# Layer 0 attention in four column tiles: sums from a matmul with ones, scaling without transposes, a probability ring of 12

## The chip, the cores and the metric

One Trainium2 chip, eight cores, one program on all of them. Two cores share a sequence (batch of 4, 1024 tokens, width 128); in layer 0 both compute the whole sequence, in layer 1 each takes every other tile of queries. The metric is the device time in microseconds of the slowest core. The kernel is written engine by engine: TensorE (PE), VectorE (DVE), ScalarE (ACT), GpSimd (POOL) and the DMA queue of SyncE (SP) each run a list of steps in a fixed order and wait for each other through semaphores.

## What is computed

Two transformer layers with post-norm. Cut to what matters here, layer 0's attention:

```python
q = (x @ wq).reshape(B, T, 2, 4, 128)          # 2 key/value heads, 4 query heads on each
k_lat = (x @ wk_down).reshape(B, T, 2, 32)
v_lat = (x @ wv_down).reshape(B, T, 2, 32)
k = einsum('bkhl,ld->bkhd', k_lat, wk_up)
v = einsum('bkhl,ld->bkhd', v_lat, wv_up)
probs = softmax(where(causal, q . k * 128 ** -0.5, lowest))
y = einsum('bhrqk,bkhd->bqhrd', probs, v).reshape(B, T, 1024)
x = layernorm(x + y @ wo)
```

Behind it come an int8 matmul with a norm, an attention of 16 heads of width 8 with a norm, and an MLP with ternary weights and a norm. The kernel stays in the 32 latent columns: `wv_up` is folded into `wo`, so probabilities times `v_lat` is all that layer 0's values step makes.

## The kernel before, in words

**Groups.** Work is cut into pairs of token tiles, c = 0 to 3, of 256 queries each. A group of layer 0 is one pair and one key/value head g, with its four query heads: 8 groups, G = 0 to 7. Layer 1 has 4 groups, G = 8 to 11. For a group, `max` steps (lines 782 to 800 on PE, 1229 to 1246 on DVE) make scores with queries on the partitions and reduce them to row maxima; `split` and round `X` turn the maxima into two rows that a DMA puts under the queries. `exp` steps make the scores again, keys on the partitions, with the maximum already subtracted by the matmul (line 816); ScalarE takes the exponential into one of ten slots of `probs` (line 848, `PROBS_RING`), and POOL zeroes what the mask forbids (line 957).

**Values.** `values` steps (lines 748 to 766, 817 to 830) go in batches of two exp steps, the last batch of a layer 0 group having a third, the diagonal one. In layer 0 a step holds two heads by 256 queries, 512 columns. Its weights are `V0[:, i, g, :]`, 64 columns: 32 of latent values, one column of ones, which makes the row sums, and 31 of zeros. The two steps of a batch stand in two column tiles, at partitions 0 and 64 of `ps_acc`. A float32 matmul appears as two records. The diagonal step (`u is None`) takes the second 128 queries of all four heads, two heads to a tile (line 761). Layer 1's values (line 756) use four column tiles of 32 partitions, one for each head, 128 columns each.

**After a group.** `take` (line 855) copies `ps_acc` to `OT`, 128x512, with ScalarE. Round `F` (line 687) transposes it in four 128-column pieces into a `ps_pt` bank; DVE takes the reciprocal of the row sums (line 1106, eight per partition) and multiplies (line 1108, two products of 128x128) into `act0`. Round `A` (line 692), once for each pair of groups, transposes `act0` back, four pieces, and ScalarE copies that to `aT0` (line 836). Round `Y` (line 698) multiplies with `wvo`; the residual, norm, int8 matmul and the queries and keys of layer 1 follow (`Y` to `heads` in `TAIL0`). `take` of a group waits until `F` of the group two before is done, since `OT` has two places.

**What sets the order.** `engine_orders` (lines 273 to 386) plans all engine lists at once from the costs in `COST` and `stages`, the dependencies in `needs_of`, and due times shifted by `BONUS` and `EARLY`. Rounds share two `ps_pt` banks, score matmuls for maxima three `ps_s` banks, exp scores two `ps_st` banks; `ps_acc` is one bank. `KEEP_WARM` puts bfloat16 matmuls of 512 columns with no use (line 780) ahead of some rounds. DVE's list holds the maxima of both layers, F's scaling, the norms' statistics and the quantization, in one line.

Of the kernel before, what the change touches and what calls it, by code (L numbers as in the profile page):

```python
# [29 lines left out]
P = 128  # L30
# [95 lines left out]
ST_RING, S_RING, ACC_RING, PT_RING, PROBS_RING, NM_RING = 2, 3, 1, 2, 10, 4  # L126
# [5 lines left out]
TAIL0 = (("round", "A"), ("round", "Y"), ("part", "norm1"), ("round", "QX"), ("round", "FF"), ("part", "norm2"), ("round", "XT"),  # L132
# [13 lines left out]
def mlp_slots(first):  # L146
# [6 lines left out]
CHAIN = {"exp": 650, "values": 400, "max": 700}  # L153
# [8 lines left out]
    "F 11": 3, "Z 3": 1, "XT3 3": 10, "H (3, 0)": 1, "O 3": 2, "A1 1": 4, "XT3 0": 2, "Y 0": 4, "A1 3": 1, "H (3, 1)": 1, "XT3 1": 2,  # L162
    "X 4": 5, "FF 0": 1,
# [3 lines left out]
    "V": (('pe', 1200), ('act', 480)), "WVO": (('pe', 590), ('dve', 330)), "RHS": (('pe', 60), ('dve', 195)),  # L167
# [46 lines left out]
def needs_of(step):  # L214
# [39 lines left out]
    if name == "gelu":  # L254
# [5 lines left out]
        "F": lambda: [(("take", arg), 0)], "A": lambda: [r("F", KV0 * arg + 1)], "Y": lambda: [r("A", arg), r("WVO")], "norm1": lambda: [r("Y", arg)],  # L260
# [12 lines left out]
def engine_orders():  # L273
# [9 lines left out]
    chains += [[(("take", G), ("round", "F", G))[k] for G in range(len(GROUPS)) for k in range(2)]]  # L283
# [107 lines left out]
    "X": 40000, "F": 60000, "ternary": 40000, "XT": 0, "Z": -100000, "split": 60000, "WVO": 10000, "abs": 5000, "V1": 5000, "norm1": -20000,  # L391
# [933 lines left out]
```

## Time and profile before

| | |
|---|---|
| time, median of 3 runs | 238.07 us (237.89 to 238.64) |
| the profiled execution | 238.16 us |
| its span, slowest core | 236.0 us |
| spans of the eight cores | 232.9 to 236.0 us |
| granted TensorE clock, mean of each core | 0.991 to 1.000 |
| instructions | 4846: PE 1557 matmuls and as many weight loads, DVE 571, ACT 242, POOL 132 |

All rows below are of that one execution on its slowest core. "Busy" counts the time in which an engine had an instruction under way; matmuls are pipelined and their ends are modelled, so the start of the next record tells more than the end of one. PE is the matmul side of TensorE, PEld its weight loads, which run ahead of and beside matmuls. A line number such as L764 is that of the kernel.

### The profile page before, as it was taken

To read this page: it belongs to the slowest core of one execution; us is meant where nothing else is said; L and a number is where in the kernel's file an instruction comes from. 1 tells how busy PE (TensorE), PEld (TensorE's weight loads), DVE (VectorE), ACT (ScalarE), POOL (GpSimd) and SP (SyncE) were. 2 spreads that over 40 slices of the span, in tenths; PEclk is the share of its full clock that TensorE was granted. 3 is DMA by queue.
4 is the path that set the end of the run, shared out by engine and by line. 5 is a ranking of instruction groups with operands and counts; after the bars stand their busy time and mean duration, and the time that the engine had idled before them with its cause. 6 is when DMAs were issued, how large, how long until landed. Compare 5 with 4: busy or idle time off the path is not lost.

```text
span 236.0 us, 4846 instructions; the slowest of 8 cores (232.9 to 236.0 us)
## 1 busy us (share of the span) xinstructions
PE 219.0 (93%) x1557; PEld 128.1 (54%) x1557; DVE 170.0 (72%) x571; ACT 124.2 (53%) x242; POOL 76.9 (33%) x132
## 2 busy tenths in 40 slices
PE   7898799999999998899899999999899999999892
PEld 4465365655585343483374438567556666554641
DVE  0289998879789999789879849999529886310531
ACT  2233637555146454255545426765486867778720
POOL 8300202031515399925332323325631101130331
PEclk9999999999999999999999999999999999999998
DMA  6920039330000223000232123000023200000000
GB/s 127 315 48 3 0 86 290 96 81 4 1 3 0 60 78 78 1 3 1 67 78 65 40 64 83 22 0 3 3 75 78 55 2 3 3 3 0 21 16 11
DMA packets 9928, 11.59 MB, mean 49 GB/s; under 512 B 2466, under 2 KB 7458, under 8 KB 9762
## 3 DMA queue, kind: packets, MB, share of 16 engines
q1 hardware_dynamic: 9808, 11.06, 17.7%
q0 software_dynamic: 96, 0.23, 0.5%
q8 instruction: 13, 0.21, 0.4%
q14 instruction: 11, 0.09, 0.1%
HBM read 4.59 MB, written 0.26 MB: 21 GB/s over the span
## 4 chain that ended last, share of the span: by engine, by line
PE 67%; DVE 14%; issue 7%; POOL 7%; ACT 3%; POOLq 0%; DVEq 0%; ACTq 0%
PE ps_st L816 14%; PE ps_s L800 13%; PE ps_acc L756 9%; PE ps_acc L764 8%; DVE scratch L1243 4%; PE ps_pt L780 3%; PE ps_pt L687 2%; PE ps_pt L717 2%; PE ps_st L770 2%; PE ps_pt L661 1%; PE ps_pt L739 1%; POOL tern L1016 1%; POOL tern L1018 1%; PE ps_pt L650 1%; PE ps_pt L713 1%
## 5 line engine op out<-in xcount | busy, mean ns | idle before, releaser
L848 ACT ACTIVATE probs<-ps_st 128x512 f32<-128x512 f32 x152 | 85.2, 597 | 50.6 <-PE ps_st L816 50.0
L1243 DVE CUSTOM_DVE_ANT_0 scratch<-ps_s,causal 128x256 bf16<-128x256 f32 (+3 forms) x128 | 63.4, 517 | 7.6 <-PE ps_s L800 6.3
L957 POOL TENSOR_SCALAR_AFFINE_SELECT probs<-probs 128x512 f32<-128x512 f32 (+1 forms) x40 | 21.7, 544 | 102.2 <-ACT probs L848 101.5
L1246 DVE TENSOR_REDUCE mx<-ps_s 128x1 f32<-128x512 f32 x64 | 43.9, 686 | 9.3 <-PE ps_s L800 8.6
L800 PE MATMUL ps_s<-KT,queries 96*128 96x512 f32 (+2 forms) x96 | 33.5, 412 | 1.7 <-DVE mx L1243 1.1
L816 PE MATMUL ps_st<-queries,KF 102*128 102x512 f32 x80 | 33.2, 450 | 1.9 <-ACT probs L848 1.9
L764 PE MATMUL ps_acc<-probs,V 128*64 128x512 f32 x128 | 34.3, 616 | 0.5 <-DVE qr L1088 0.4
L800 PE MATMUL ps_s<-KF,queries 100*128 100x512 f32 (+1 forms) x96 | 31.2, 389 | 0.0
L816 PE MATMUL ps_st<-queries,KT 98*128 98x512 f32 x72 | 27.1, 415 | 0.7 <-DMA queries<-mrow 0.5
L800 PEld LDWEIGHTS ps_s<-KT,queries 96*128 96x128 f32 x96 | 16.9, 191 | 16.1 <-DVE mx L1246 6.3
L756 PE MATMUL ps_acc<-probs,V 128*9 128x128 f32 x640 | 24.8, 274 | 0.0
L800 PEld LDWEIGHTS ps_s<-KF,queries 100*128 100x128 f32 x96 | 16.6, 189 | 9.4 <-DVE mx L1243 4.0
L816 PEld LDWEIGHTS ps_st<-queries,KF 102*128 102x128 f32 x80 | 14.6, 190 | 10.0 <-ACT probs L848 6.5
L756 PEld LDWEIGHTS ps_acc<-probs,V 128*9 128x9 f32 x640 | 13.6, 90 | 10.8 <-issue 7.1
L816 PEld LDWEIGHTS ps_st<-queries,KT 98*128 98x128 f32 x72 | 12.9, 189 | 6.4 <-ACT probs L848 4.7
L855 ACT ACTIVATE OT<-ps_acc 128x512 f32<-128x512 f32 x12 | 7.1, 595 | 11.5 <-PE ps_acc L761 9.6
L981 POOL TENSOR_SCALAR var<-mv 128x2 f32<-128x2 f32 (+1 forms) x16 | 3.8, 238 | 25.7 <-DVE mv L1050 25.5
L764 PEld LDWEIGHTS ps_acc<-probs,V 128*64 128x64 f32 x128 | 6.5, 134 | 9.6 <-issue 8.4
L982 POOL TENSOR_TENSOR rstd<-var,minus_half 128x2 f32<-128x2 f32 (+1 forms) x16 | 10.2, 637 | 1.3
L1243 DVE DVE_READ_ACCUMULATOR2_ANT mx<- 128x1 f32 x128 | 10.6, 82 | 0.1
L661 PE MATMUL ps_pt<-xT,QHLm 128*96 128x256 f32 x32 | 10.0, 448 | 0.5 <-DVE queries L1084 0.3
L780 PE MATMUL ps_pt<-causal,ident_b 128*128 128x512 bf16 x37 | 10.2, 381 | 0.1
(149 smaller groups left out, 278.5 us busy)
## 6 DMA issues: line engine op xcount, KB each, us to landing
queries<-QHLm SPq DMA_DIRECT2D x48, 64.0 KB, 2.0
queries<-QHL SPq DMA_DIRECT2D x24, 64.0 KB, 2.1
KF<-QHL SPq DMA_DIRECT2D x48, 32.0 KB, 1.9
rope<-rope_in SPq DMA_DIRECT2D x1, 1024.0 KB, 10.2
packB<-packB_in SPq DMA_DIRECT2D x1, 965.0 KB, 7.4
xT<-xT_in SPq DMA_DIRECT2D x2, 256.0 KB, 6.4
xr<-xr_in SPq DMA_DIRECT2D x1, 512.0 KB, 12.7
packB<-packB_in SPq DMA_DIRECT2D x1, 512.0 KB, 6.3
```

The lines of the kernel that those rows point to most:

```text
L661: last = pe.matmul(pt[0:SPLIT_ROWS, col(k, PAIR)], wq3[:, g, 2 * jp + k, :], xT[:, PAIR * c:PAIR * c + PAIR], start=True, stop=True)
L756: last = pe.matmul(acc[BLOCK * j:BLOCK * j + HD1 + 1, P * u:P * u + P], V1[:, i, HU * u + j, :], pr[:, P * j:P * j + P], start=(u == 0 and ...
L764: last = pe.matmul(acc[64 * u:64 * u + 64, :], V0[:, i, g, :], pr, start=(i == 0), stop=False, skip_group_check=True, tile_position=(0, 64 ...
L780: pe.matmul(bank(*a)[:, :], ident_b[:, :], causal0[:, 0:256].bitcast(BF16), start=True, stop=True)
L800: pe.matmul(ps_s[m % S_RING][:, 0:wide], q, k, start=True, stop=True).then_inc(s_full, 1)
L816: pe.matmul(out[:, :], k, q, start=True, stop=True).then_inc(st_full, 1)
L848: act.activation(probs[:, e % PROBS_RING, :], ps_st[e % ST_RING][:, :], ACT.Exp, scale=SCALE[GROUPS[E_STEPS[e][0]][0]]).then_inc(st_free, 1)
L855: act.activation(OT[:, G % 2, :], ps_acc[G % ACC_RING][:, :], ACT.Copy).then_inc(acc_free, 1)
L957: return pool.affine_select(out=view, in_=view, compare_op=ALU.is_ge, fill=0.0, base=0, pattern=[[0, heads], [1, P]], channel_multiplier=-1)
L982: pool.tensor_tensor(rstd[:, k, 0:tiles], var[:, k, 0:tiles], minus_half[:, 0:tiles], ALU.pow).then_inc(rstd_ready, 1)
L1243: dve.tensor_tensor_reduce(out=scratch[:, m % 2, 0:w], in0=src, in1=(causal0, causal1)[l][:, 512 - w:512], scale=1.0, scalar=LOWEST, op0=A ...
L1246: dve.reduce_max(dst, src, axis=AX.X).then_inc(s_free, 1)
```

## The change

Layer 0's values get four column tiles of 32 partitions, one for each query head, as layer 1 has them. `V0` keeps its 32 latent columns only. Each step is multiplied twice: by the values into columns 0 to 255 of `ps_acc`, and by 32 columns of ones into columns 256 to 511, so each head's row sums stand on the same 32 partitions as its values, once for each of them. The group leaves the accumulator with head and latent column on the partitions and queries along the row, which is what round `Y` reads. So DVE takes the reciprocal of the sums in `OT`, 128x256, and multiplies 128x256 into `aT0` (step `scale`); rounds `F` of layer 0, round `A`, the copy behind it and `act0` go. `take` of a group waits for `scale` of the group two before. The `probs` ring grows to 12. The memsets of `V0` go. The tables `KEEP_WARM`, `COST`, `BONUS` and `EARLY` change; `Y` no longer waits for `A`.

```diff
-ST_RING, S_RING, ACC_RING, PT_RING, PROBS_RING, NM_RING = 2, 3, 1, 2, 10, 4
+ST_RING, S_RING, ACC_RING, PT_RING, PROBS_RING, NM_RING = 2, 3, 1, 2, 12, 4
...
-TAIL0 = (("round", "A"), ("round", "Y"), ("part", "norm1"), ...
+TAIL0 = (("round", "Y"), ("part", "norm1"), ...
...
 KEEP_WARM = {
-    "F 11": 3, "Z 3": 1, "XT3 3": 10, "H (3, 0)": 1, "O 3": 2, "A1 1": 4, "XT3 0": 2, "Y 0": 4, "A1 3": 1, "H (3, 1)": 1, "XT3 1": 2,
-    "X 4": 5, "FF 0": 1,
+    "F 11": 3, "Z 3": 1, "XT3 3": 10, "H (3, 0)": 1, "Y 0": 4, "H (3, 1)": 1, "XT3 1": 2, "X 4": 5, "FF 0": 1, "KS 3": 1, "FF 2": 1, "O 0": 2,
+    "A1 1": 6, "F 9": 2,
 }
...
-    "A": (('pe', 430), ('act', 480)), "Y": (('pe', 870), ('dve', 1150), ('pool', 910)), "QX": (('pe', 110), ('act', 270)),
+    "scale": (('dve', 780),), "Y": (('pe', 870), ('dve', 1150), ('pool', 910)), "QX": (('pe', 110), ('act', 270)),
...
-        "F": lambda: [(("take", arg), 0)], "A": lambda: [r("F", KV0 * arg + 1)], "Y": lambda: [r("A", arg), r("WVO")], "norm1": lambda: [r("Y", arg)],
+        "F": lambda: [(("take", arg), 0)], "scale": lambda: [(("take", arg), 0)] + ([r("Y", arg // KV0 - 2)] if arg >= 2 * KV0 else []),
+        "Y": lambda: [p("scale", KV0 * arg + 1), r("WVO")], "norm1": lambda: [r("Y", arg)],
...
 BONUS = {
-    "X": 40000, "F": 60000, "ternary": 40000, "XT": 0, "Z": -100000, "split": 60000, "WVO": 10000, "abs": 5000, "V1": 5000, "norm1": -20000,
+    "X": 40000, "F": 60000, "ternary": 60000, "XT": 0, "Z": -100000, "split": 60000, "WVO": 10000, "abs": 5000, "V1": 60000, "norm1": -20000,
...
-                elif name == "A":
-                    for g in range(KV0):
-                        pe.wait_ge(*freed("F", KV0 * arg + g))
-                        for t in range(2):
-                            last = pe.transpose(pt[:, col(2 * g + t)], act0[:, arg % 2, t, g, :], ident[:, :])
                 elif name == "Y":
-                    pe.wait_ge(*freed("A", arg))
+                    pe.wait_ge(scaled, KV0 * arg + KV0)
...
-                elif u is None:
-                    for jp in range(2):
-                        out = acc[64 * jp:64 * jp + 64, :].rearrange("p (j n) -> p j n", j=2)[:, :, P:PAIR]
-                        last = pe.matmul(out, V0[:, i, g, :], pr[:, PAIR * jp:PAIR * jp + PAIR].rearrange("p (j n) -> p j n", j=2),
-                                         start=False, stop=True, skip_group_check=True, tile_position=(0, 64 * jp))
                 else:
-                    last = pe.matmul(acc[64 * u:64 * u + 64, :], V0[:, i, g, :], pr, start=(i == 0), stop=False, skip_group_check=True,
-                                     tile_position=(0, 64 * u))
+
+                    w = V0[:, i, g, :] if weights is None else weights
+                    n0, n, heads = (P, P, range(REP)) if u is None else (0, PAIR, (2 * u, 2 * u + 1))
+                    for k, j in enumerate(heads):
+                        last = pe.matmul(acc[BLOCK * j:BLOCK * j + LAT, at + n0:at + n0 + n], w, pr[:, n * k:n * k + n],
+                                         start=(u is not None and i == 0 and at == 0), stop=(u is None), skip_group_check=True,
+                                         tile_position=(0, BLOCK * j))
...
                     for e in batch:
                         last = values(e)
+                    if GROUPS[G][0] == 0:
+                        for e in batch:
+                            last = values(e, ones[:, 0:LAT], PAIR)
...
                     if G >= 2:
-                        act.wait_ge(*full("F", G - 2))
+                        act.wait_ge(*(full("F", G - 2) if G - 2 >= NG0 else (scaled, G - 1)))
...
+                elif name == "scale":
+                    l, c, g = GROUPS[arg]
+                    sums = OT[:, arg % 2, PAIR:]
+                    dve.wait_ge(acc_free, arg + 1)
+                    then(dve.reciprocal(sums, sums))
+                    dve.tensor_tensor(aT0[:, c % 2, g, :, :].rearrange("p t n -> p (t n)"), OT[:, arg % 2, 0:PAIR], sums, ALU.mult).then_inc(scaled, 1)
```

Besides `scale`, these costs of the planner change: V 1200/480 to 1080/384, RHS 195 to 156, F on PE 430 to 344, QS 335 to 368, hi 370 to 462, heads 1000 to 600, ternary 1500 to 1875 ns, and the lag of `exp` in `CHAIN` from 650 to 600. `BONUS` also moves V1, norm2, norm3, lo, XT3, hi and A1's neighbours, and `EARLY` gets seven more entries (QS 3, ternary (0, 0), exp 3, norm2 0, rot 2, XT 1, Q (0, 0)).

## Rows read from the trace of the kernel before

**Rows 1.** The page: span, and busy us (share) and instructions of each engine.
```profile
span 236.0 us, 4846 instructions; the slowest of 8 cores (232.9 to 236.0 us)
...
PE 219.0 (93%) x1557; PEld 128.1 (54%) x1557; DVE 170.0 (72%) x571; ACT 124.2 (53%) x242; POOL 76.9 (33%) x132
```

**Rows 2.** 40 to 145 us: busy of PE, PEld, DVE, ACT, POOL; clock, DMA share, GB/s.
```profile
40.00:145.00 105.00, 101.03 (x512) 55.18 (x510) 89.99 (x307) 51.33 (x103) 43.45 (x61) 1.00 0.18 46
```

**Rows 3.** Waits of VectorE, 40 to 145 us: us, times, longest.
```profile
DVE mx L1246 <- PE ps_s L800: 4.4, 3, 2.7
DVE packA L1140 <- PE ps_pt L717: 2.8, 3, 2.2
DVE scratch L1243 <- PE ps_s L800: 2.2, 5, 0.8
DVE r L1119 <- PE ps_pt L698: 1.1, 1, 1.1
DVE rsum L1106 <- PE ps_pt L687: 0.7, 2, 0.5
DVE xq L1124 <- PE ps_pt L707: 0.5, 1, 0.5
```

**Rows 4.** Waits of TensorE's weight loads, 40 to 145 us.
```profile
PEld ps_s L800 <- DVE mx L1243: 7.2, 15, 1.7
PEld ps_s L800 <- DVE mx L1246: 6.3, 11, 0.8
```

**Rows 5.** Timeline of TensorE, 40 to 50 us: start, length of merged records, what.
```profile
41.14 1.08 PE L764 MATMUL ps_acc<-probs,V 128*64 128x512 f32 x4 [0.36 <-DVE qr L1088]
42.02 0.63 PE L761 MATMUL ps_acc<-probs,V 128*64 128x256 f32 x4
42.59 0.66 PE L687 MATMUL ps_pt<-ident,OT 128*128 128x128 f32 x4
43.00 0.83 PE L800 MATMUL ps_s<-KT,queries 96*128 96x512 f32 x3
...
47.04 1.04 PE L780 MATMUL ps_pt<-causal,ident_b 128*128 128x512 bf16 x4
47.91 1.05 PE L698 MATMUL ps_pt<-wvo,aT 128*128 128x128 f32 x8
```

**Rows 6.** Timeline of TensorE, 144 to 154 us: a batch of layer 1's values and its successor.
```profile
148.91 0.62 PE L756 MATMUL ps_acc<-probs,V 128*9 128x128 f32 x16
149.47 0.62 PE L800 MATMUL ps_s<-KF,queries 100*128 100x256 f32 x2
```

**Rows 7.** Timeline of VectorE, 42.5 to 45.5 us: round F of the first two groups.
```profile
43.28 0.21 DVE L1106 RECIPROCAL rsum<-ps_pt 128x8 f32<-128x8 f32 x1 [0.55 <-PE ps_pt L687]
43.52 0.49 DVE L1108 TENSOR_TENSOR act<-ps_pt,rsum 128x128 f32<-128x128 f32 x2
43.93 0.68 DVE L1246 TENSOR_REDUCE mx<-ps_s 128x1 f32<-128x512 f32 x1
44.52 0.20 DVE L1106 RECIPROCAL rsum<-ps_pt 128x8 f32<-128x8 f32 x1
```

**Rows 8.** Groups of VectorE by form: shapes, count, busy us, mean ns, idle before.
```profile
L1246 DVE TENSOR_REDUCE mx<-ps_s 128x1 f32<-128x512 f32 x64 | 43.9, 686 | 9.3 <-PE ps_s L800 8.6
...
L1124 DVE TENSOR_TENSOR xq<-ps_pt,rsb 128x256 f32<-128x256 f32 x4 | 1.7, 418 | 0.5 <-PE ps_pt L707 0.5
...
L1106 DVE RECIPROCAL rsum<-ps_pt 128x8 f32<-128x8 f32 x8 | 1.6, 200 | 0.7 <-PE ps_pt L687 0.7
L1111 DVE RECIPROCAL rsum<-ps_pt 128x16 f32<-128x16 f32 x4 | 1.0, 256 | 1.3 <-PE ps_pt L687 1.2
...
L1175 DVE TENSOR_REDUCE nms<-mx 128x16 fp32r<-128x16 f32 x2 | 0.3, 159 | 0.0
```

**Rows 9.** Timeline of all engines from 73.2 us: GpSimd and VectorE.
```profile
73.34 2.16 POOL L1007 TENSOR_TENSOR QHLm<-QHL,packB 128x512 fp32r<-128x512 f32 x2 [0.55 <-DVE QHL L1204]
73.45 0.95 DVE L1176 TENSOR_TENSOR nms<-nm,nms 128x8 fp32r<-128x8 f32 x1
```

More of the change, by code:

```diff
@@ L123, in batch_of @@
     return next(k for k, (b, u0, n) in enumerate(BATCHES) if b == G and u0 <= u < u0 + n)
[L126 removed]
+ST_RING, S_RING, ACC_RING, PT_RING, PROBS_RING, NM_RING = 2, 3, 1, 2, 12, 4
 DIRECT = 2
[L132 removed]
+TAIL0 = (("round", "Y"), ("part", "norm1"), ("round", "QX"), ("round", "FF"), ("part", "norm2"), ("round", "XT"),
          ("round", "KS"), ("round", "QS"), ("round", "V1"), ("part", "own"), ("part", "rot"), ("part", "hi"), ("part", "lo"), ("part", "heads_hi"), ("part", "heads"))
@@ L152 @@
 HANDOFF = 200
-CHAIN = {"exp": 650, "values": 400, "max": 700}
+CHAIN = {"exp": 600, "values": 400, "max": 700}
 LANDS = {"WQ": 3900, "K": 4600, "V": 8000, "WVO": 15000, "rhs": 15000, "QD": 4600, "Q": 4600}
@@ L239, in needs_of @@
         G = a[0]
-        return [(("values", VALUES_OF[LAST_E[G]]), 0)] + ([r("F", G - 2)] if G >= 2 else [])
+        return [(("values", VALUES_OF[LAST_E[G]]), 0)] + ([r("F", G - 2) if G - 2 >= NG0 else p("scale", G - 2)] if G >= 2 else [])
     name, arg = a
@@ L282, in engine_orders @@
     chains += [[("move", "QS", (s, u)) for u in range(UNITS1)] for s in range(PAIRS)] + [[("move", "out", s)] for s in range(PAIRS)]
-    chains += [[(("take", G), ("round", "F", G))[k] for G in range(len(GROUPS)) for k in range(2)]]
+    chains += [[(("take", G), ("part", "scale", G) if G < NG0 else ("round", "F", G))[k] for G in range(len(GROUPS)) for k in range(2)]]
     chains += [[(kind, name, c) for kind, name in TAIL0] for c in range(PAIRS)]
@@ L390 @@
 BONUS = {
-    "X": 40000, "F": 60000, "ternary": 40000, "XT": 0, "Z": -100000, "split": 60000, "WVO": 10000, "abs": 5000, "V1": 5000, "norm1": -20000,
-    "KS": 20000, "A": 60000, "FF": 5000, "norm2": -5000, "Y": 9000, "V": 5000, "norm4": 200000, "norm3": 0, "lo": 200000, "heads": -10000,
-    "SUM": -5000, "gelu": 10000, "QX": 60000, "A1": -20000, "XT3": 20000, "own": -10000, "rot": 60000, "take": 20000, "Q": -8000,
-    "hi": -60000, "O": 17000,
+    "X": 40000, "F": 60000, "ternary": 60000, "XT": 0, "Z": -100000, "split": 60000, "WVO": 10000, "abs": 5000, "V1": 60000, "norm1": -20000,
+    "KS": 20000, "scale": 60000, "FF": 5000, "norm2": 3000, "Y": 9000, "V": 5000, "norm4": 200000, "norm3": 40000, "lo": 40000,
+    "heads": -10000, "SUM": -5000, "gelu": 10000, "QX": 60000, "A1": -20000, "XT3": 40000, "own": -10000, "rot": 60000, "take": 20000,
+    "Q": -8000, "hi": -63000, "O": 17000,
 }
@@ L397 @@
     "gelu 0": 20000, "norm4 1": -1000, "exp 10": -300, "out 1": -300, "gelu 3": 3000, "WQ 0": -1000, "norm4 3": 60000, "SUM 0": -60000,
-    "values 10": -1000, "max 9": 3000, "KS 1": -1000, "A1 2": 20000,
[2 rows of a table added]
 }
@@ L745, in fill, with values @@
                 return last
-            def values(e):
+            def values(e, weights=None, at=0):
                 G, u, i = E_STEPS[e]
@@ L1100, in consume @@
                     rs = rsum[:, G % 2, :]
-                    if l == 0:
-                        o = pt[:, :].rearrange("p (j t h w) -> p j t h w", j=2, t=2, h=2)
-                        rs = rs[:, 0:8].rearrange("p (j t h) -> p j t h", j=2, t=2)
-                        dst = act0[:, c % 2, :, g, :].rearrange("p t (h j w) -> p j t h w", h=2, j=2)
-                        then(dve.reciprocal(rs.rearrange("p j t h -> p (j t h)"), pt[:, :].rearrange("p (n w) -> p n w", w=2 * LAT)[:, :, LAT]))
-                        for j in range(2):
-                            last = dve.tensor_tensor(dst[:, j], o[:, j, :, :, 0:LAT], rs[:, j].unsqueeze(3).to_broadcast([P, 2, 2, LAT]), ALU.mult)
-                    else:
-                        o = pt[:, :].rearrange("p (n w) -> p n w", w=BLOCK)
-                        then(dve.reciprocal(rs, o[:, :, HD1]))
-                        last = dve.tensor_tensor(act1[:, c, :].rearrange("p (n d) -> p n d", d=HD1), o[:, :, 0:HD1],
-                                                 rs.unsqueeze(2).to_broadcast([P, H1, HD1]), ALU.mult)
+                    o = pt[:, :].rearrange("p (n w) -> p n w", w=BLOCK)
+                    then(dve.reciprocal(rs, o[:, :, HD1]))
+                    last = dve.tensor_tensor(act1[:, c, :].rearrange("p (n d) -> p n d", d=HD1), o[:, :, 0:HD1],
+                                             rs.unsqueeze(2).to_broadcast([P, H1, HD1]), ALU.mult)
                     take(name, arg, last)
```

18 lines of the change are left out of this document (7 added, 11 removed), and 5 rows, old and new, of tables (COST, EARLY).

## The prediction

> **What bounds the kernel now.** I read the page first: TensorE is busy for 219.0 of 236.0 us, VectorE for 170.0 [rows 1], so whatever shortens TensorE's line should shorten the time. That is an average. All eight groups of layer 0 leave their accumulator between 40 and 145 us, so the second view is the busy time in that stretch: of its 105.0 us TensorE is busy for 101.03, VectorE for 89.99, GpSimd for 43.45 and ScalarE for 51.33, at full granted clock [rows 2]. VectorE is thus idle for 15.0 us there, and the third view says what ends that idle time: six kinds of wait for TensorE, 4.4 + 2.8 + 2.2 + 1.1 + 0.7 + 0.5 = 11.7 us [rows 3]. The fourth view turns it round: in the same stretch TensorE's weight loads for the score matmuls stand behind VectorE's maxima for 7.2 + 6.3 = 13.5 us [rows 4]. So in layer 0 these two engines hold each other up by turns, and this change takes work from the first and gives work to the second.
>
> **What leaves TensorE.** Round F of layer 0 (8 times) and round A (4 times) go, each of four 128-column transposes. One such four starts at 42.59 and the next matmul at 43.00 [rows 5]: 0.41 us. 12 x 0.41 = 4.9 us less. The two rounds also gave up a ps_pt bank each; I book nothing for that, since no wait for those banks is long enough to show among the rows I use.
>
> **The values matmuls.** Each fp32 matmul is two records. Before, a batch of two steps ran two column tiles beside each other: four records of 512 columns start at 41.14, the next records at 42.02, so two deep they take 0.88, or 0.44 for 512 columns; the four of 256 columns behind them take 0.57 [rows 5], which is 0.44 and some 0.13 for leaving the tiles. Layer 1 already runs the new form with short columns: 16 records of 128 columns on four tiles, from 148.91 to 149.47, 0.56 us [rows 6], which is four deep by 0.11, and 0.12 over. So four tiles do overlap and weight loads do not stack up. A new batch is 16 records of 256 columns (values and ones), four deep by 0.22 = 0.88, and 0.12 over: the same 1.00 us. The diagonal step goes from two deep by 256 columns to four deep by 128, 0.44 either way. I take zero; the ends are -1.0 us (32 batches, each with 0.03 of lighter first weight load) and +1.6 us (0.05 each, if 32-column weights show where 9-column ones do not).
>
> **Warming matmuls.** They go from 37 to 40. Four stand between 47.04 and 47.91 [rows 5], 0.22 each: +0.65 us; nothing if all three new ones fall into waits.
>
> **What VectorE gives up and gets.** Giving up: an F of layer 0 holds it from 43.28 to 43.93 [rows 7], 0.65 us. Getting: a reciprocal of 128x256 and a product of 128x256. The product is an ordinary operation, 0.42 us [rows 8]. As in F, it starts 0.04 after the reciprocal's end, and what follows starts 0.08 before its own [rows 7]. No reciprocal of this length is in the trace. The lower end is an ordinary operation again, 0.42 us. The near rows speak against that: an ordinary small operation with 16 elements takes 159 ns, the reciprocal takes 200 ns with 8 elements and 256 with 16 [rows 8], so 7.0 ns for each further element where ordinary ones need (686 - 418) / 256 = 1.05. Along that line 256 elements take 256 + 240 x 7.0 ns = 1.94 us, which I use, being the only rows of the same instruction. The upper end charges the whole of the 16-element row by element, 16 ns each: 4.1 us.
>
> The Trainium skill (VectorE: DVE Perf Modes, Walkthrough: the 8-slice pipeline in each mode) says that the reciprocal is an iterated divide with a repeat count of 8. That agrees with the slope of 7.0 against 1.05 in direction, and at the 0.96 GHz that the page gives it makes an estimate of 256 x 8 / 0.96 = 2.13 us plus start-up.
>
> So one scale holds VectorE for 1.94 + 0.04 + 0.42 - 0.08 = 2.32 us, 1.67 more than F, and eight of them 13.4 us more. There is a second price. F read its operand from PSUM; the new product reads two from SBUF. One VectorE operation of that kind, which should be as short as the small ones above, took 0.95 us when it started behind a GpSimd product [rows 9]. GpSimd is busy for 41% of the stretch, with 61 instructions of 0.71 us on average [rows 2], so a scale waits 0.41 x 0.36 = 0.15 us on average, 1.2 us in all (ends 0 and 8 x 0.8). Together VectorE gets 14.6 us more in a stretch where it has 15.0 idle.
>
> The Trainium skill (SBUF — State Buffer, Who interferes with whom) has this as a rule: a VectorE instruction with two SBUF inputs contends with a GpSimd instruction that reads SBUF. The 0.95 us row agrees.
>
> **What covers it.** Of the idle time the 11.7 us that end in a wait for TensorE can be filled: while VectorE is late, TensorE goes on until the three ps_s banks are full. That leaves 14.6 - 11.7 = 2.9 us which delay the maxima, and with them the scores queued behind them on TensorE. If the cover were gone altogether, all 14.6 would be on the path.
>
> **Priced at zero.** Four ScalarE copies go; it has over half of the stretch free. In the chain of a pair, transposes, F, transposes and copy (about 0.41 + 0.65 + 0.41 + 0.6) give way to one scale of 2.4, so round Y is no earlier. The ring of 12: ScalarE stands for a slot only when it is ten steps ahead of the values, and in a stretch where it is half idle [rows 2] it is the scores that it lacks; ends -1 and 0. V0's memsets and its copy-out stand before the stretch, on engines that wait for loads. No DMA is added or removed. The new planner tables move steps about; I cannot price an order without its trace, so I take zero with 2 us to either side.
>
> **Sum.** -4.9 + 0.65 + 2.9 = -1.35 us. The profiled execution took 238.16 us, 2.16 around its span, which is the median of 238.07 but for 0.09; from the median it makes **236.7 us**.
>
> **Rivals.** (1) VectorE becomes the bound. Its place is the first two groups, whose F stand at 43.28 and 44.52 [rows 7]: two scales there add 3.6 us with no room between, while the three banks are full, and the planner reckons 780 ns for a step of 2.3, so every later scale also comes where the order left no gap. If only half of the 11.7 covers, 8.75 us remain: -4.25 + 8.75 = +4.5, 242.6 us. It decides once over 4.25 us stay uncovered. For it: the 13.5 us [rows 4]. Against: TensorE's own load falls in the same stretch. (2) The reciprocal steps each element eight times at the ordinary pace: 256 x 8 x 1.05 + 0.16 = 2.31 us, 0.37 more on each of eight, 3.0 in all, none covered: 239.7 us. The page of the Trainium skill named with the reciprocal above describes this case. The slope of 7.0 is nearer to it than to an ordinary one. (3) The reciprocal is ordinary when long, and the extra in short rows is start-up: a scale is 0.80, 0.15 over F, with the port wait 2.4 us in all, under the 11.7. Then -4.25 stands: 233.8 us. Against it: the slope; for it: only two lengths were seen. (4) The freed TensorE time is not on the path, the two engines trading waits as before: the added and the saved cancel, 238 us. (5) The tiles do not overlap at 32 columns, so the values double: the rows of layer 1 exclude most of it; under 2 in 100, left out.
>
> **Numbers.** A measurement of this kernel can tell 0.3%, some 0.7 us, from no change. Chances: forecast 0.34, (1) 0.24, (2) 0.11, (3) 0.23, (4) 0.08. The forecast gives faster but for 0.04 of it that its reordering term puts within 0.3%. Faster 0.30 + 0.23 = 0.53; same 0.04 + 0.08 = 0.12; slower 0.35. The range runs from 1 us under (3) to (1), 232.8 to 242.8; outside lie the upper half of (1) and the ends of the reordering.
>
> **What would show it.** The reciprocal's row in the new page: near 1.9 us for the forecast, 2.3 for (2), 0.4 for (3). TensorE's instructions go from 1557 by -160 - 48 + 640 + 3 to 1992; its 16-record batches should start about 1.0 us before their successor. VectorE's idle between the first scale and the last should shrink to some 3 us; if the weight loads' waits for the maxima grow well past 13.5 us, it is (1). The forecast is wrong if the reciprocal is short, or if it is long and TensorE's idle time grows by more than it saved.

## The result and the profile after

The changed kernel took 242.64 us (242.00 to 245.17, four runs), the kernel before 237.98 us beside it: a ratio of 1.0218 with a 95% interval of 1.0151 to 1.0285. (The ratio is not the quotient of the two medians, 1.0196; it also counts a fifth execution, of 243.47 us.) It is slower, where the forecast was faster. The profiled execution is the longest, 245.17 us with a span of 243.5 us. In some executions the cores of a die ran at a lower granted clock and longer; the medians here leave those out, while the expectations below quote medians that count them, up to 0.8 us higher.

The page of the changed kernel: span, engines, granted clock, and the group of the new reciprocal.

```profile
span 243.5 us, 5682 instructions; the slowest of 8 cores (237.3 to 243.5 us)
...
PE 219.0 (90%) x1985; PEld 135.7 (56%) x1992; DVE 180.0 (74%) x563; ACT 122.4 (50%) x238; POOL 76.4 (31%) x130
...
PEclk9799999599997999999999998899999999999999
...
L1171 DVE RECIPROCAL OT<-OT 128x256 f32<-128x256 f32 x8 | 14.0, 1746 | 0.0
```

1992 weight loads are what the prediction counted; seven matmul records are missing from the trace. The reciprocal takes 1.75 us, near the 1.94 that the prediction used, so rivals 2 (2.31 us) and 3 (an ordinary operation) are out at once. VectorE's busy time rose by 10.0 us over [rows 1], and TensorE's did not fall. The same window as [rows 2], in the changed kernel (which is longer, so the window holds a little less of its work):

```profile
40.00:145.00 105.00, 96.08 (x858) 58.75 (x864) 92.31 (x283) 46.88 (x92) 43.39 (x61) 0.95 0.16 39
```

The prediction said that VectorE's idle time would shrink to some 3 us there. It is 105.0 - 92.3 = 12.7 us, against 15.0 before. What grew is TensorE's idle time: 8.9 us, against 4.0. That is 4.9 us more, where 4.25 were to be saved, one of the signs that the prediction named for its being wrong. And the granted clock of the stretch is 0.95, where it was 1.00. The waits of VectorE in the same stretch, which answer to [rows 3] (us, times, longest):

```profile
DVE mx L1238 <- PE ps_s L796: 5.3, 3, 2.8
DVE scratch L1235 <- PE ps_s L796: 2.5, 7, 0.5
DVE r L1105 <- PE ps_pt L694: 1.3, 2, 0.8
```

The prediction wanted to fill 11.7 us of such waits. These three kinds still make 9.1. The waits of TensorE's weight loads, which answer to [rows 4]:

```profile
PEld ps_s L796 <- DVE mx L1238: 6.1, 11, 1.9
PEld ps_s L796 <- DVE mx L1235: 5.9, 12, 1.4
...
PEld ps_pt L680 <- DVE qr L1083: 2.0, 1, 2.0
PEld ps_pt L694 <- DVE packA L1130: 1.7, 1, 1.7
```

The two waits for maxima are no longer than before (12.0 against 13.5 us), but the weight loads of two rounds on ps_pt (lines 680 and 694) now stand behind VectorE too. The timeline shows how two reciprocals do it. First VectorE, then TensorE, from 63 us:

```profile
63.58 1.75 DVE L1171 RECIPROCAL OT<-OT 128x256 f32<-128x256 f32 x1
65.37 0.80 DVE L1172 TENSOR_TENSOR aT<-OT 128x256 f32<-128x256 f32 x1
66.09 0.68 DVE L1238 TENSOR_REDUCE mx<-ps_s 128x1 f32<-128x512 f32 x1
...
70.28 1.74 DVE L1171 RECIPROCAL OT<-OT 128x256 f32<-128x256 f32 x1
72.06 0.42 DVE L1172 TENSOR_TENSOR aT<-OT 128x256 f32<-128x256 f32 x1
```

```profile
64.79 0.61 PE L759 MATMUL ps_acc<-probs,ones 128*32 128x256 f32 x8
66.82 0.71 PE L796 MATMUL ps_s<-KT,queries 96*128 96x256 f32 x2 [1.42 <-DVE mx L1238]
...
72.58 2.04 PE L694 MATMUL ps_pt<-wvo,aT 128*128 128x128 f32 x8 [1.24 <-issue]
```

The maximum that would free a score bank is queued behind the reciprocal and its product. TensorE finishes the values that it has and then stands for 1.42 us. The second reciprocal holds it by another way: round Y waits for the scale itself, whose product ends at 72.48, and Y starts at 72.58 after a stand of 1.24 us (the trace books it as issue; that it is this wait follows from the kernel's `pe.wait_ge(scaled, ...)` ahead of Y). Behind the eight reciprocals TensorE stands for 0.78 to 1.66 us each. Stretches of 4 us from 64 us, with the columns of [rows 2], show what follows:

```profile
64.00:68.00 4.00, 2.58 (x31) 1.27 (x31) 3.97 (x9) 0.51 (x2) 1.87 (x3) 1.00 0.02 5
68.00:72.00 4.00, 3.21 (x38) 1.72 (x30) 3.90 (x9) 2.25 (x4) 0.95 (x2) 1.00 0.00 0
72.00:76.00 4.00, 3.42 (x13) 3.22 (x14) 3.38 (x15) 0.25 (x2) 0.01 (x1) 0.57 0.00 0
```

TensorE is busy for 2.58 and 3.21 of 4 us, and in the third stretch its granted clock is 0.57, most of it the lower level of 1.2 GHz. The values themselves came as predicted. One batch of two steps, and its successor:

```profile
94.46 0.64 PE L759 MATMUL ps_acc<-probs,V 128*32 128x256 f32 x8
94.92 0.61 PE L759 MATMUL ps_acc<-probs,ones 128*32 128x256 f32 x8
95.46 0.96 PE L796 MATMUL ps_s<-KT,queries 96*128 96x512 f32 x3
```

From 94.46 to 95.46 are 1.00 us, the price in the prediction.

### The profile page after: what moved, and what is told of

Its sections match the earlier page's. It is cut to its first block, busy times and chain, and to the rows that moved or that the text cites. A ratio compares the mean times of both kernels' runs of the same rounds, so it can differ in the third digit from the quotient of the medians.

```text
span 243.5 us, 5682 instructions; the slowest of 8 cores (237.3 to 243.5 us)
## 1 busy us (share of the span) xinstructions
PE 219.0 (90%) x1985; PEld 135.7 (56%) x1992; DVE 180.0 (74%) x563; ACT 122.4 (50%) x238; POOL 76.4 (31%) x130
## 4 chain that ended last, share of the span: by engine, by line
PE 64%; DVE 20%; issue 9%; ACT 3%; DMA 2%; POOL 0%; POOLq 0%; SPq 0%; DVEq 0%; ACTq 0%
PE ps_st L812 15%; PE ps_s L796 15%; PE ps_acc L759 10%; PE ps_acc L752 8%; DVE scratch L1235 5%; DVE OT L1171 4%; PE ps_pt L694 2%; DMA xT<-xT_in 2%; DVE mx L1238 2%; PE ps_pt L776 2%; PE ps_pt L713 2%; PE ps_pt L709 2%; PE ps_pt L735 1%; PE ps_pt L662 1%; PE ps_pt L740 1%
## 5 line engine op out<-in xcount | busy, mean ns | idle before, releaser
L1238 DVE TENSOR_REDUCE mx<-ps_s 128x1 f32<-128x512 f32 x64 | 43.9, 685 | 10.9 <-PE ps_s L796 10.5
L952 POOL TENSOR_SCALAR_AFFINE_SELECT probs<-probs 128x512 f32<-128x512 f32 (+1 forms) x40 | 21.7, 544 | 92.5 <-ACT probs L847 92.2
L796 PE MATMUL ps_s<-KT,queries 96*128 96x512 f32 (+2 forms) x96 | 34.7, 424 | 4.3 <-DVE mx L1238 2.2
L796 PE MATMUL ps_s<-KF,queries 100*128 100x512 f32 (+1 forms) x96 | 33.2, 401 | 1.1 <-DVE mx L1235 1.0
L796 PEld LDWEIGHTS ps_s<-KT,queries 96*128 96x128 f32 x96 | 17.9, 200 | 15.9 <-DVE mx L1238 5.9
L759 PE MATMUL ps_acc<-probs,V 128*32 128x256 f32 (+1 forms) x320 | 22.8, 377 | 0.0
L759 PE MATMUL ps_acc<-probs,ones 128*32 128x256 f32 (+1 forms) x320 | 22.1, 368 | 0.0
L752 PEld LDWEIGHTS ps_acc<-probs,V 128*9 128x9 f32 x640 | 13.9, 90 | 10.2 <-issue 8.4
L812 PEld LDWEIGHTS ps_st<-queries,KT 98*128 98x128 f32 x72 | 13.8, 201 | 4.9 <-ACT probs L847 2.3
L1171 DVE RECIPROCAL OT<-OT 128x256 f32<-128x256 f32 x8 | 14.0, 1746 | 0.0
L759 PEld LDWEIGHTS ps_acc<-probs,ones 128*32 128x32 f32 x320 | 10.5, 113 | 5.8 <-issue 0.5
L759 PEld LDWEIGHTS ps_acc<-probs,V 128*32 128x32 f32 x320 | 7.4, 111 | 10.1 <-issue 7.8
L977 POOL TENSOR_TENSOR rstd<-var,minus_half 128x2 f32<-128x2 f32 (+1 forms) x16 | 10.2, 639 | 1.3
```

The lines of the kernel that those rows point to most:

```text
L752: last = pe.matmul(acc[BLOCK * j:BLOCK * j + HD1 + 1, P * u:P * u + P], V1[:, i, HU * u + j, :], pr[:, P * j:P * j + P], start=(u == 0 and ...
L759: last = pe.matmul(acc[BLOCK * j:BLOCK * j + LAT, at + n0:at + n0 + n], w, pr[:, n * k:n * k + n], start=(u is not None and i == 0 and at ...
L796: pe.matmul(ps_s[m % S_RING][:, 0:wide], q, k, start=True, stop=True).then_inc(s_full, 1)
L812: pe.matmul(out[:, :], k, q, start=True, stop=True).then_inc(st_full, 1)
L952: return pool.affine_select(out=view, in_=view, compare_op=ALU.is_ge, fill=0.0, base=0, pattern=[[0, heads], [1, P]], channel_multiplier=-1)
L977: pool.tensor_tensor(rstd[:, k, 0:tiles], var[:, k, 0:tiles], minus_half[:, 0:tiles], ALU.pow).then_inc(rstd_ready, 1)
```

## Experiments

All times are medians; the kernel before had medians of 237.9 to 238.5 us beside them, and the interval is that of the ratio to it. Differences of times in the text are rough by 1 to 2 us, and the ratios give somewhat other values; for the main ones these stand beside them.

| run | us | ratio | interval |
|---|---|---|---|
| changed kernel | 242.64 | 1.0218 | 1.0151 to 1.0285 |
| e1 product for reciprocal | 233.58 | 0.9802 | 0.9740 to 0.9864 |
| e2 Ln and Exp, planner told | 240.71 | 1.0092 | 1.0057 to 1.0127 |
| e3 old tables | 252.85 | 1.0560 | 1.0517 to 1.0603 |
| e4 ring of 10 | 244.88 | 1.0281 | 1.0220 to 1.0342 |
| e5 Ln and Exp, order kept | 232.06 | 0.9749 | 0.9704 to 0.9795 |
| e6 planner told of the reciprocal | 253.33 | 1.0622 | 1.0573 to 1.0671 |
| e7 before, with reciprocals | 250.93 | 1.0524 | 1.0487 to 1.0560 |
| e8 more warming | 241.51 | 1.0134 | 1.0088 to 1.0179 |
| e9 reciprocal in groups 0 and 1 | 235.28 | 0.9870 | 0.9848 to 0.9892 |
| e10 reciprocal in groups 4 to 7 | 238.12 | 0.9985 | 0.9956 to 1.0014 |
| e11 product, old tables | 243.48 | 1.0190 | 1.0142 to 1.0239 |
| e12 before, half reciprocals | 244.97 | 1.0275 | 1.0237 to 1.0312 |
| e13 e5 with doubled scores | 234.91 | 0.9848 | 0.9808 to 0.9888 |
| e14 e5 with a ring of 10 | 230.80 | 0.9683 | 0.9635 to 0.9731 |
| e15 e5 with old due times | 238.96 | 1.0020 | 0.9987 to 1.0054 |
| e16 e5 with old costs | 239.48 | 1.0038 | 1.0013 to 1.0063 |

### Is it the reciprocal? (e1, e9, e10)

e1 puts a product of the same shape in the reciprocal's place (so the division is left out) and keeps everything else, the order too.

```diff
-                    then(dve.reciprocal(sums, sums))
+                    then(dve.tensor_tensor(sums, sums, sums, ALU.mult))
```

> The reciprocal of 128x256 is replaced by an ordinary product of the same shape (the sums times themselves), so the division by the row sums is left out and the output is not the reference's; nothing else changes, and the planner's 780 ns now fits the step. Theory A (the 1.75 us reciprocals on VectorE's line are the loss, partly through the clock that falls while TensorE stands behind them): the eight scales get 1.3 us shorter each, 10.6 us, and the time comes to 232 to 235.5 us, with no stretch of halved clock left in the middle of the span. Theory B (the planner's new order is the loss): above 239.5 us, since the order is the same. Theory C (four column tiles or the reduced TensorE load let the clock fall by themselves): the stretches of halved clock near 42, 72 and 150 us stay and the time is above 238 us.

It took 233.58 us, 9.06 us less than the changed kernel. The instruction there is now ordinary, and TensorE waits less for the maxima than in any kernel above. The group by form, then the waits of the weight loads from 40 to 145 us:

```profile
L1172 DVE TENSOR_TENSOR OT<-OT 128x256 f32<-128x256 f32 x8 | 3.5, 439 | 0.0
```

```profile
PEld ps_s L796 <- DVE mx L1239: 5.7, 17, 0.8
...
PEld ps_s L796 <- DVE mx L1236: 3.1, 10, 0.4
```

The granted clock from 40 to 145 us is 1.00 again, as theory A wanted it, so theories B and C are out:

```profile
40.00:145.00 105.00, 102.36 (x973) 62.88 (x974) 93.57 (x317) 53.05 (x103) 47.54 (x67) 1.00 0.19 47
```

The eight instructions became shorter by 14.0 - 3.5 = 10.5 us, and the kernel by 9.06: 86% of what VectorE held longer was paid (9.9 us by the ratios, or 94%; the interval of the changed kernel alone is 1.6 us to either side). e9 and e10 ask where, with the reciprocal in some groups and the product in the others.

```diff
+                    if arg < 2:        # e10: arg >= 4
                         then(dve.reciprocal(sums, sums))
+                    else:
+                        then(dve.tensor_tensor(sums, sums, sums, ALU.mult))
```

> The changed kernel with the reciprocal kept only in the first two of the eight groups of layer 0; in the other six the scale is an ordinary product with the sums (the division is left out there). With no reciprocal at all the kernel took 233.6 us, with all eight 242.6. Theory (each reciprocal stands on the path by about 1.1 us, wherever it is): 233.6 + 2 x 1.1 = 235.9 us, 235 to 237. Rival (the place of the loss is the first two groups, as rival 1 of the prediction put it): at least half of the 9 us comes back, 238 us or more.

> The changed kernel with the reciprocal kept only in the last four groups of layer 0, an ordinary product in the first four (the division is left out there). Theory (equal shares of 1.1 us each): 233.6 + 4 x 1.1 = 238.1 us, 237 to 239.5. Rival (the first two groups carry the loss): 235 us or less.

Two early ones cost 235.28 - 233.58 = 1.7 us, 0.85 each; four late ones cost 4.5 us, 1.14 each; all eight 1.13 each. The loss does not sit in the first two groups, as rival 1 had it.

### Is there any cover? (e7, e12)

These two need no other scale, no other tables and no fewer transposes: they add an unused reciprocal to the kernel before, behind each F of layer 0.

```diff
+        spare = sb("spare", [P, 2, PAIR])
...
+            pool.memset(spare[:, :, :], 1.0)
...
                             last = dve.tensor_tensor(dst[:, j], o[:, j, :, :, 0:LAT], ...
+                        dve.reciprocal(spare[:, 1, :], spare[:, 0, :])     # e12: half of each row
```

> The kernel before, with a reciprocal of 128x256 on spare data put behind each of the eight F's of layer 0 on VectorE; nobody reads its result and the bank is released ahead of it. It adds 8 x 1.75 = 14.0 us to VectorE alone, with the old order and TensorE's old load. By the prediction's cover (11.7 of 15.0 idle us can be filled) the time rises by 2 to 4 us, to 240 to 242; by half the cover, 8 us, to 246; if VectorE's line were wholly covered, 238.5 or less; if clock falls come on top, 248 or more.

> The kernel before with an unused reciprocal of half the size (128 x 128, about 0.9 us) behind each of the eight final steps of layer 0 on VectorE, 7.2 us in all; the whole size, 14.0 us, cost 12.7 us. Theory (each stop of VectorE is passed on in proportion, about nine tenths): 238.2 + 6.5 = 244.5 us, 243 to 246. Rival (short stops lie in VectorE's idle time and only long ones come through): 240 us or less.

The added instructions, by form, in e7 and then in e12 (count, busy us, mean ns):

```profile
L1111 DVE RECIPROCAL spare<-spare 128x256 f32<-128x256 f32 x8 | 13.9, 1743 | 0.0
```

```profile
L1111 DVE RECIPROCAL spare<-spare 128x128 f32<-128x128 f32 x8 | 7.5, 943 | 0.0
```

e7 pays 250.93 - 238.21 = 12.7 us for 13.9, e12 pays 244.97 - 237.92 = 7.05 us for 7.5: 91% and 94%, or 90% and 87% by the ratios. Net, the cover is 1.2 and 0.5 us, not 11.7. The timelines of e7 show why, VectorE first, then TensorE:

```profile
42.96 1.74 DVE L1111 RECIPROCAL spare<-spare 128x256 f32<-128x256 f32 x1
44.62 0.63 DVE L1249 TENSOR_REDUCE mx<-ps_s 128x1 f32<-128x512 f32 x1
...
45.79 1.74 DVE L1111 RECIPROCAL spare<-spare 128x256 f32<-128x256 f32 x1
47.45 0.23 DVE L1246 CUSTOM_DVE_ANT_0 scratch<-ps_s,causal 128x128 bf16<-128x128 f32 x1
...
52.87 0.42 DVE L1122 TENSOR_TENSOR r<-ps_pt,xr 128x256 f32<-128x256 f32 x1 [2.65 <-PE ps_pt L699]
...
107.04 0.69 DVE L1143 TENSOR_TENSOR packA<-ps_pt,rope 128x512 f32<-128x512 f32 x1 [2.16 <-PE ps_pt L718]
...
149.52 0.69 DVE L1249 TENSOR_REDUCE mx<-ps_s 128x1 f32<-128x512 f32 x1 [2.67 <-PE ps_s L801]
```

```profile
45.30 0.39 PE L801 MATMUL ps_s<-KT,queries 96*128 96x256 f32 x1 [1.43 <-DVE mx L1249]
...
47.75 0.99 PE L801 MATMUL ps_s<-KT,queries 96*128 96x512 f32 x2 [1.16 <-DVE mx L1246]
```

These two reciprocals are followed by stands of TensorE of 1.43 and 1.16 us: the score banks run out long before the reciprocal ends. Of the next five one (at 62.29) is followed by no stand of 0.2 us, four by 0.74 to 1.28 us. VectorE's own long waits fill very little. The one for packA is 2.16 us long, as in [rows 3] (longest 2.2), and the longest one for a maximum is 2.67 (there 2.7); one of 1.5 us for a maximum is gone, but the one for r has grown by as much, from 1.1 to 2.65. They are few, each hangs on work of TensorE that is itself late, and so they move along with the delay. In the same stretch as [rows 4], the weight loads of e7, then of e12, wait for the maxima:

```profile
PEld ps_s L801 <- DVE mx L1246: 11.9, 18, 2.0
PEld ps_s L801 <- DVE mx L1249: 9.8, 14, 1.8
```

```profile
PEld ps_s L801 <- DVE mx L1246: 12.1, 19, 2.6
...
PEld ps_s L801 <- DVE mx L1249: 6.4, 11, 1.1
```

21.7 and 18.5 us, from 13.5. The page of e7 says the same of VectorE's whole span:

```profile
span 248.0 us, 4855 instructions; the slowest of 8 cores (244.9 to 248.0 us)
...
PE 221.5 (89%) x1557; PEld 127.7 (52%) x1557; DVE 182.1 (73%) x579; ACT 124.9 (50%) x242; POOL 77.5 (31%) x133
```

VectorE is idle for 248.0 - 182.1 = 65.9 us, and was for 236.0 - 170.0 = 66.0 before [rows 1]. Nothing of its idle time was filled on balance. But the stands are not all that is paid, for the granted clock fell too. From 40 to 145 us, e7 first, then e12:

```profile
40.00:145.00 105.00, 94.11 (x447) 51.07 (x447) 93.02 (x289) 46.69 (x91) 41.19 (x56) 0.98 0.15 38
```

```profile
40.00:145.00 105.00, 98.28 (x457) 52.34 (x457) 90.39 (x294) 48.38 (x93) 42.25 (x59) 0.97 0.15 39
```

It was 1.00 [rows 2]. As an estimate, the lower clock took 0.02 x 94 = 1.9 us of TensorE's time in e7 and 0.03 x 98 = 2.9 in e12. If all of that is on the path, the stops alone cost 9.9 of the 11.8 us by which the profiled execution of e7 is longer than that of the kernel before (249.92 against 238.16), and 4.4 of 7.3 in e12 (245.42). The cover by itself would then be 4.0 us of 13.9 and 3.1 of 7.5, and the clock takes most of it back. The expectation of e7 had named this case, 248 us or more.

### The reciprocal on another engine (e2, e5)

ScalarE has half of the stretch free. Here it takes the logarithm of the sums as it copies the accumulator out, and then the exponential of its negative; VectorE keeps the product alone.

```diff
-                    act.activation(OT[:, G % 2, :], ps_acc[G % ACC_RING][:, :], ACT.Copy).then_inc(acc_free, 1)
+                    acc, sums = ps_acc[G % ACC_RING], OT[:, G % 2, PAIR:]
+                    if G < NG0:
+                        act.activation(sums, acc[:, PAIR:], ACT.Ln)
+                        act.activation(OT[:, G % 2, 0:PAIR], acc[:, 0:PAIR], ACT.Copy).then_inc(acc_free, 1)
+                        act.wait_ge(acc_free, G + 1)
+                        act.activation(sums, sums, ACT.Exp, scale=-1.0).then_inc(inverted, 1)
...
-                    dve.wait_ge(acc_free, arg + 1)
-                    then(dve.reciprocal(sums, sums))
+                    dve.wait_ge(inverted, arg + 1)
```

e2 also tells the planner the new durations (take 1030, scale 340 ns), which gives another order; e5 leaves 480 and 780, and with them the order of the changed kernel.

> Same result by another way: ScalarE takes the logarithm of the sums while it copies the accumulator out, then the exponential of its negative, and VectorE is left with the one product; the planner is told 1030 ns for the copy-out of a layer 0 group and 340 for the scale. VectorE gets 8 x 1.75 us less, ScalarE 8 x 0.6 to 0.9 us more in a stretch where it is half idle. Theory A: 231.5 to 235.5 us, faster than the kernel before. Theory B or C: above 239 us. If ScalarE's longer copy-out holds the one accumulator bank, TensorE waits up to 8 x 0.6 us and the time is 236 to 239 us.

> The logarithm and exponential on ScalarE again, but the planner keeps the costs that it had (480 ns for the copy-out, 780 for the scale), so every engine's order is that of the changed kernel and of the run with an ordinary product. Theory: the run before it lost its gain to the order that other costs gave; then 233 to 236 us here. Rival: ScalarE's 0.6 us more between the last values and round Y, or the accumulator held longer, is the loss; then 238.5 us or more here too.

e5 is the fastest kernel that computes the whole reference but for e14, which differs from it in the ring alone: 232.06 us, 2.5% under the kernel before. Its new operations on ScalarE, by form:

```profile
L859 ACT ACTIVATE OT<-OT 128x256 f32<-128x256 f32 x8 | 3.3, 418 | 0.3
L856 ACT ACTIVATE OT<-ps_acc 128x256 f32<-128x256 f32 x8 | 3.1, 384 | 13.3 <-PE ps_acc L759 13.3
L857 ACT ACTIVATE OT<-ps_acc 128x256 f32<-128x256 f32 x8 | 3.0, 378 | 0.0
```

Logarithm 0.38, copy 0.38, exponential 0.42 us: ScalarE pays 8 x (0.38 + 0.38 + 0.42 - 0.60) = 4.6 us more, and VectorE keeps the product, 0.64 us with its port waits. e5 came out 0.9 us below the range expected. With costs nearer to the new durations in the planner, e2 lost 8.65 us of this again, by the order alone; the 231.5 to 235.5 us expected of it did not come.

### What the order is worth (e3, e6, e11, e15, e16)

e3 gives the changed kernel the tables of the kernel before (KEEP_WARM, COST, CHAIN, BONUS, EARLY); e6 changes one number in the new ones, `"scale": 780` to 2150 ns, about what a scale really takes. e11 is e3 with e1's product. e15 and e16 give e5 the old BONUS and EARLY, or the old COST and CHAIN. Of each one line:

```diff
-    "V": (('pe', 1080), ('act', 384)), ...            # e3, e11, e16
+    "V": (('pe', 1200), ('act', 480)), ...
...
-    "norm2": 3000, ... "norm3": 40000, "lo": 40000,    # e3, e11, e15
+    "norm2": -5000, ... "norm3": 0, "lo": 200000,
...
-    "scale": (('dve', 780),), ...                      # e6
+    "scale": (('dve', 2150),), ...
```

> The changed kernel with the planner tables of before (warming matmuls, costs, due times), only A's entries becoming those of scale: the retuning is undone, all else stays. Theory A: the reciprocals are still there, the time stays within 239 to 248 us; the difference from 242.6 is what the retuning gives or takes, which the prediction put at zero with 2 us to either side. Theory B: 238 us or less.

> The changed kernel with 2150 ns in place of 780 as the planner's cost of a scale, so the order makes room for the reciprocal; no instruction is added or removed. If the loss is that the reciprocal comes where the order left no gap, 236 to 240 us. If VectorE simply has too much to do between 40 and 150 us, or if any new order is worse than the tuned one, 242 us or more.

> The changed kernel with an ordinary product in place of every reciprocal (the division is left out) and with the planner's cost and due tables of the kernel before. The changed kernel with those old tables took 253.6 us against 242.6 with the new ones. Theory A (the new tables are worth about 11 us because of where they put the work of the new values batches, with or without a slow scale): 244 to 245 us. Theory B (they are worth it only because they hide the reciprocals): 237 us or less.

> The kernel of e5 with the due tables of the kernel before (BONUS and EARLY) and the new costs. All old tables together cost the kernel with the ordinary product 9.9 us. If the due times carry it: 240 to 242 us; if the costs do: 234 us or less.

> The kernel of e5 with the costs of the kernel before (COST and CHAIN) and the new due tables. If the costs carry the 9.9 us: 240 to 242 us; if the due times do: 234 us or less. If both halves are bad alone, the tables only fit each other and what each is worth can't be split.

Old tables cost 10.2 us with the reciprocals (e3, 8.1 by the ratios, and more than was expected) and 9.9 without (e11, 9.2 by the ratios): the retuning does not hide the reciprocals, and they cost about as much in the old order, 252.85 - 243.48 = 9.4 us. e6 costs 10.7 us although its number is the truer one; this does not tell a VectorE that has too much to do from an order that is merely worse. Either half of the old tables alone costs e5 6.9 or 7.4 us, so the halves only fit each other; of what was expected it is the third case, named with e16. Which entries matter was not tried.

### TensorE's time, the clock and the ring (e13, e8, e4, e14)

e13 issues every fourth transposed score matmul of layer 0 of e5 twice, which gives about the time of the transposes back to TensorE and nothing to any other engine.

```diff
+                    if l == 0 and e % 4 == 2:
+                        pe.matmul(out[:, :], k, q, start=True, stop=True)
                     pe.matmul(out[:, :], k, q, start=True, stop=True).then_inc(st_full, 1)
```

> The kernel of e5 (reciprocal as Ln and Exp on ScalarE, 232.1 us) with every fourth transposed score matmul of layer 0 (ps_st, 512 columns, 18 of 72) issued twice. Two of them in a row take 0.47 us in the trace, so this gives TensorE 18 x 0.24 = 4.2 us more in layer 0, about what the twelve rounds of transposes took (4.9 us), and VectorE and ScalarE nothing. Theory (TensorE's time in layer 0 is on the path, as the -4.9 of the prediction's sum has it): 232.1 + 3.5 to 4.2 = 235.6 to 236.3 us. Rival 4 of the prediction (TensorE's freed time is not on the path): 233 us or less.

From e13's timeline, an added one (L813) and its own successor (L814):

```profile
61.36 0.40 PE L813 MATMUL ps_st<-queries,KT 98*128 98x512 f32 x1
61.59 0.63 PE L814 MATMUL ps_st<-queries,KT 98*128 98x512 f32 x2
...
72.12 0.40 PE L813 MATMUL ps_st<-queries,KT 98*128 98x512 f32 x1
72.36 0.40 PE L814 MATMUL ps_st<-queries,KT 98*128 98x512 f32 x1
```

18 x 0.235 = 4.2 us were added, and 234.91 - 232.06 = 2.85 us paid, two thirds; by the two ratios it is 0.0099 x 238 = 2.4 us, so the share is rough. The time lies between the two expectations: in e5 TensorE's time in layer 0 is on the path, but not all of it, and rival 4 falls. e8 adds six warming matmuls to each of rounds Y 1 and Y 3 of the changed kernel.

```diff
-    "A1 1": 6, "F 9": 2,
+    "A1 1": 6, "F 9": 2, "Y 1": 6, "Y 3": 6,
```

> The changed kernel with six more warming matmuls ahead of round Y of pairs 1 and 3, where TensorE stood idle behind the scale (70.8 to 72.6 us for pair 1) and its granted clock was halved next. If the clock's fall is a part of the loss of its own, the stretches at 1.2 GHz near 72 and 150 us go and the time falls by 1.5 to 4 us, to 238.5 to 241. If the falls cost nothing, or the matmuls only delay Y, 242 to 245 us.

It takes 241.51 us, 1.1 less (2.0 by the ratios), in spite of 12 matmuls more, between the two expectations, and the intervals overlap. Seven of the eight cores have a mean granted clock of 0.99 or more in the profiled execution, four in that of the changed kernel. This net gain does not bound what the falls cost. An estimate from the rows of 40 to 145 us puts it higher: at 0.95, where e1 has 1.00, the lower clock took up to 0.05 x 96 = 4.8 us of TensorE's time, which leaves 7.8 of the 12.6 us between the two profiled executions (245.17 and 232.56) to the stops themselves. So the falls, which come behind the stops, are the smaller part of the loss but no small one, on the slowest core of the longest execution; in that execution a core at a mean clock of 0.990 still has a span of 237.3 us, longer than any core of the kernel before (232.9 to 236.0). The ring was set back in the changed kernel (e4) and in e5 (e14).

```diff
-ST_RING, S_RING, ACC_RING, PT_RING, PROBS_RING, NM_RING = 2, 3, 1, 2, 12, 4
+ST_RING, S_RING, ACC_RING, PT_RING, PROBS_RING, NM_RING = 2, 3, 1, 2, 10, 4
```

> The changed kernel with 10 places of probabilities in place of 12. Theory A, and the prediction's zero for the ring: within 1.5 us of 242.6. A rival by which the longer ring changes the order for the worse: 240 us or less; if the ring helped, 245 us or more.

> The kernel of e5 with the probability ring back at 10. If the ring matters only because VectorE's stops make the score matmuls run ahead (with the reciprocals, 10 cost 2.3 us): within 0.7 us of 232.1. If it is worth about 2 us by itself: 234 us or more.

With the reciprocals, 10 is slower by 2.2 us, the intervals still overlapping; without them it is 1.3 us faster, also within the intervals. By itself the ring of 12 is worth nothing that these runs can tell.

## Why the prediction was wrong

The step that failed is **What covers it**: "Of the idle time the 11.7 us that end in a wait for TensorE can be filled: while VectorE is late, TensorE goes on until the three ps_s banks are full." The cover is, net, 1.2 us of 13.9 (e7), 0.5 of 7.5 (e12), 1.4 of 10.5 (changed kernel against e1), and by the estimates above some 3 to 4 us of 7.5 to 13.9 before the clock takes its share. The reason given was nearly right in words and wrong in size: TensorE does go on, but only for the banks and the few values at hand, and then stands for 0.8 to 1.7 us behind a stop of 1.75. The second error is in whose idle time it was. Idle time that ends in a wait for TensorE is not slack: TensorE was busy for 101 of 105 us, so what VectorE waited for came late by the stops that VectorE had made, and the waits moved along (66.0 us idle before, 65.9 in e7). The sentence "these two engines hold each other up by turns" in the same prediction already says so; the sum then treated one of them as free.

The other steps:

- **The clock** had no term at all. The prediction read it as full [rows 2] and let it stay so. It fell to 0.95 in the changed kernel, 0.98 in e7 and 0.97 in e12, and stayed at 1.00 in e1, whose VectorE makes no long stop.
- **The reciprocal's length**, 1.94 us from the slope of two short rows: 1.75 us, 1.6 us too much over eight. The product with its port waits: 8 x (0.608 - 0.425) = 1.5 us of waits, against 1.2. VectorE got 14.0 + 4.9 - 8 x 0.65 = 13.7 us more, against 14.6. This part held. Its busy time rose by 10.0 only, as other operations came out shorter, in e1 too (the sixteen of 128x128 into `x` took 6.4 us before and 5.3 in the changed kernel).
- **-4.9 us for the transposes**: the instructions left (TensorE is busy for 215.4 us in e1 and 213.7 in e5, against 219.0 before), and the values batch kept its 1.00 us. Time given back to TensorE in e13 costs two thirds of itself, so about 3 us of the 4.9 were to be had if that share of e5 holds here; this term was too large, though not by enough to turn the sign.
- **Order at zero, 2 us to either side**: too narrow. With the same instructions, but for the number of warming matmuls in e3 and e11, five other sets of tables took 7 to 11 us longer (e2, e3 or e11, e6, e15, e16). This hides in every sum here: at nine tenths the 13.7 us would cost 12.3, and two thirds of 4.9 - 0.65 give back 2.8, which from 238.0 would make 247.5 us. The same sum for the ordinary product (3.5 + 4.8 - 5.2 = 3.1 us more on VectorE) gives 238.0. With the old tables the kernels lie 5.4 and 5.5 us above these sums (e3, e11), with the new ones 4.9 and 4.4 below (changed kernel, e1). The order is the only thing seen that is large enough for these differences; that is argued, not shown, since the order can't be held while its instructions change. That e1 lies on the 233.8 us of rival 3 is therefore partly luck: without the retuning, that kernel takes 243.5 us.
- **Ring of 12 at zero**: within its ends as far as the runs can tell.
- **Rival 1** has the right time, 242.6 us (the end of the range, 242.8, does not quite agree with it), and the right sign, and VectorE's stops did come through. Its place was wrong (equal shares, e9 and e10) and its half cover is not what was found for the reciprocals, nor has it the clock; these errors and the order together made its number, so that it fits is luck. Rivals 2, 3 and 4 fell by the reciprocal's row, by the same row, and by e13.

## What to carry to other kernels

When two engines wait for each other by turns and the one is nearly full, price every microsecond given to the other as paid, about nine tenths here with the clock's falls counted in; its idle time is where it stands behind the first, not room. Ask which instruction frees the buffer that the busy engine needs next, and what now stands in front of it: one long operation in that queue costs its length less the few instructions that the other has at hand, so move it to an engine off that ring (e5). Whether the reciprocal in two halves, with a maximum between them, would have cost less was not tried. Where an order comes from a planner with hand-set tables, an order that was not tuned for the instructions at hand may cost as much as the change itself, and truer costs do not mean a better order.

## What the runs showed of the hardware

- The reciprocal goes by the element: 0.20 us for 8 and 0.256 for 16 [rows 8], 0.943 for 128 (e12) and 1.743 for 256 (e7), so 6.25 ns for each further element between the last two, against 1.05 of an ordinary operation. The Trainium skill (VectorE: DVE Perf Modes, Walkthrough: the 8-slice pipeline in each mode) has it as an iterated divide with a repeat count of 8, from which the estimate was 2.13 us and start-up for 256; the measured 1.75 us is less and decides.
- Of the eight products behind the reciprocals the median took 0.425 us and the longest 1.17. The one at 65.37 above, 0.80 us, began while GpSimd ran a product from 64.80 to 65.89, and ended at 66.17, 0.28 after it; the longest began at 49.01 beside one that ended at 49.90, and ended at 50.18, 0.28 after it too. The Trainium skill (SBUF — State Buffer, Who interferes with whom) says that a VectorE instruction with two SBUF inputs contends with a GpSimd instruction that reads SBUF; the trace agrees.
- A stop of VectorE can cost twice: after stands of TensorE of 1.42 and 1.24 us the granted clock of a 4 us stretch was 0.57 in the changed kernel, in a part of the kernel where it had been 1.00 before, and over 40 to 145 us it was 0.95, against 1.00.
